# A decoder layer with experts: rows given to experts in blocks on demand

## The edit

Each expert owns blocks of 128 rows, opened when a token needs one: the first 16 experts of a group from the front of its buffer, the others from the back. So tile n is at the fixed place n. A row carries 256 features, its code and its expert's number (1088 bytes) in a single scatter per choice. The buffer is cleared piece by piece during stage one. Stage two reads each tile's expert from its first row; the tables are dropped. The first expert weights are loaded at the end of stage one. The combine has four buffers instead of two, and the adds and the store come one step later.

```diff
 # stage one, SyncE
-for c in range(NE // SLOTS):
-    sp.dma_start(clear[c, :, :], zeros).then_inc(list_clear, 16)
-for g in range(NGRP):
-    for k in range(KC):
-        sp.dma_start(xs_d[g][k].rearrange("(e n) d -> n e d", n=N)[0:P, :, :], blank[:, :, :].broadcast_to([P, E, P])).then_inc(list_clear, 16)
 def iteration(t):
...
+    clear_blocks(t.item(0))
+    if t.item(0) == NB:
+        sp.wait_ge(mixed, NB * NG)
+        for piece in range(PIECES):
+            load_next(sp, 0, piece)
+def clear_blocks(i):
+    first, last = clear_to(i - 1), clear_to(i)     # 4 blocks per end in 5 iterations, then 2, to TILES // 2
...
+    wait(sp, cleared, CLEAR * (i - FIRST_CLEAR))
+    for xs in xs_d:
+        for a, b in ((first, last), (TILES - last, TILES - first)):
+            sp.dma_start(xs[a * P:b * P, :].rearrange("(n p) d -> p n d", p=P),
+                         blank[:, :, :].broadcast_to([P, b - a, ROW])).then_inc(cleared, 16)
 # stage one, TensorE, job "rank"
 nc.tensor.matmul(o[:, 0:NE], before_b[:, :], hot_b[:, :, :]..., start=True, stop=False)
-last = nc.tensor.matmul(o[:, 0:NE], ones_b[:, :], picked[:, :], start=False, stop=True)
+nc.tensor.matmul(o[:, 0:NE], ones_b[:, :], picked[:, :], start=False, stop=True)
+last = nc.tensor.matmul(o[:, NE:2 * NE], ones_b[:, :], picked[:, :], start=True, stop=True)
 # stage one, VectorE
+beyond = rank >= blocks; rank_first = rank + first; opens = count > blocks
+opened = opens * sign; free_block = scan(same_end, opened)       # -> filled
 # stage one, GpSimd
+def open_blocks(b):      # waits filled; seven tensor operations of 128x64, one copy
...
+    steps.done(g.tensor_tensor(rows_of, beyond, step_first, ALU.mult))
...
+    g.tensor_tensor(rows_of, rank_first, rows_of, ALU.add).then_inc(rows_of_ready, 1)
+def token_rows(b):
...
+    nc.gpsimd.tensor_copy(xrow[p][:, :, 0:D], spread(x2[p][:, :], 1, SLOTS))
+    nc.gpsimd.tensor_scalar(xrow[p][:, :, CODE], code[:, :], float(b * P * SLOTS), None, ALU.add).then_inc(xrow_ready, 1)
 def scatter(b, s):
-    for what, j in SCATTERS[s]:                    # 8 half rows and 4 codes
+    for j in SCATTERS[s]:                          # 4 rows
+        nc.gpsimd.indirect_dma_start(
+            xs_d[j // TOPK][:, :], bass.IndirectOffsetOnAxis(ap=place[p][:, j:j + 1].bitcast(U32), axis=0),
+            xrow[p][:, j, :], None).then_inc(placed[p], 16)
 # stage one, VectorE, one iteration later than before
 def place_tokens(t):
+    dve.wait_ge(rows_of_ready, b + 1)
+    hot_rank = hot * rows_of; xrow[p][:, :, OWNER] = choice; rank_b = sum(hot_rank); place = rank_b * P
 # stage two, start
-    (tables from the counts: some 50 linked VectorE operations, stores and loads of spans_d and tab_d, 8 gathers of codes)
+for g in range(NGRP):
+    sp.dma_start(owners[0:1, g * TILES:(g + 1) * TILES, :],
+                 xs_d[g].rearrange("(n p) d -> p n d", p=P)[0:1, :, CODE:OWNER + 1]).then_inc(owners_in, 16)
+    (four VectorE operations pack the owners into tabs)
 # stage two, SyncE, each tile
-sp.reg_load(rows[q], firsts[0:1, n:n + 1])
-wait(sp, xgt_made, n - NX + 1)                     # NX = 10
-row = sp.snap(rows[q], min_val=0, max_val=E * N - P)
-for k in range(KC):
-    sp.dma_start(xg_s[q][:, k * P:(k + 1) * P], xs_d[g[0]][k][bass.ds(row, P), :]).then_inc(xg_in[q], 16)
-if b and b.live(2):
+wait(sp, to_made, n - NX + 1)                      # NX = 12
+sp.dma_start(xg_s[q][:, :], xs_d[g[0]][n % TILES * P:(n % TILES + 1) * P, :]).then_inc(xg_in[q], 16)
+if b and b.live(3):
...                                                # the store of acc0 waits for acc0_ready of this item
 # stage two, VectorE, each tile
+v.tensor_tensor(to[:, n % NTO:n % NTO + 1], xg_s[n % NX][:, CODE:CODE + 1], spare_no[:, n % SPARE:n % SPARE + 1],
+                ALU.max).then_inc(to_made, 1)
-if b and b.live(1):                                # part and acc0 of two buffers
+if b and b.live(2):                                # part and acc0 of four buffers
```

More of the change, by code:

```diff
@@ L161, in decoder_layer @@
     SPARE = 4
-    TA = -(-NT // (P * PACK)) * PACK
+    ROW = D + 16
+    CODE, OWNER = D, D + 1
     x2_d = nc.dram_tensor("x2_d", (N, D), F32).ap()
[L164 to L167, removed]
+    xs_d = [nc.dram_tensor(f"xs{g}_d", (TILES * P, ROW), F32).ap() for g in range(NGRP)]
+    y_d = nc.dram_tensor("y_d", (SPARE * P + N * SLOTS, D), F32).ap()
+    y_of_token = y_d[SPARE * P:SPARE * P + N * SLOTS, :].rearrange("(t s) d -> t (s d)", s=SLOTS)
     acc_d = nc.dram_tensor("acc_d", (N, D), F32).ap()
-    tab_d = nc.dram_tensor("tab_d", (P * TA // PACK,), I32).ap()
-    spans_d = nc.dram_tensor("spans_d", (3, P * TA), I32).ap()
     keep = ExitStack()
@@ L199, in decoder_layer, with load_next @@
         MOE_LOAD = 16 * PIECES
+        moe_at = -(-nc.sbuf_base // 32) * 32
+        moe = nc.alloc_sbuf_tensor_at("moe", [P, 3 * HALF, WCOL], F32, offset=moe_at)
+        moe_cols = moe[:, :, :].rearrange("p e n -> p (e n)")
+        thirds = [moe[:, n * HALF:(n + 1) * HALF, :] for n in range(3)]
+        moe_in = sem("moe_in")
+        def load_next(eng, n, piece):
+            g, half = divmod(n, 2)
+            if n and piece == 0:
+                eng.wait_ge(moe_in, n * MOE_LOAD)
+            load_experts(eng, thirds[(n + 1) % 3], half * HALF, *((g0, u0, d0), (g1, u1, d1))[g], moe_in, piece)
         with ExitStack() as one:
@@ L202, in sb @@
                 return tile(one, name, shape, dt)
-            wq_s, wk_s, wv_s = ([sb(f"{n}{h}", [P, KC, HD], F32R) for h in "hl"] for n in ("wq_", "wk_", "wv_"))
+            wqkv = sb("wqkv", [P, 3, 2, KC, HD], F32R)
+            qT = sb("qT", [P, 4, PAIRS, P])
+            kT = sb("kT", [P, 3, PAIRS, P])
+            v_s = [sb(f"v{p}", [P, HD]) for p in (0, 1)]
+            prob = [sb(f"prob{p}", [P, GH, P]) for p in (0, 1)]
+            split_s = sb("split_s", [P, KC * HD])
+            assert nc.sbuf_base == moe_at + 2 * HALF * WCOL * 4
+            wq_s, wk_s, wv_s = ([wqkv[:, n, h, :, :] for h in (0, 1)] for n in range(3))
             wo_s = [sb(f"wo_{h}", [P, PAIRS, D], F32R) for h in "hl"]
@@ L214, in decoder_layer @@
             own8, own_head = sb("own8", [P, XPC]), sb("own_head", [P, XHALF])
-            split_s = sb("split_s", [P, KC * HD])
             iota_e = sb("iota_e", [P, E])
[L217 to L220, removed]
+            code = sb("code", [P, SLOTS])
+            blank = sb("blank", [P, 1, ROW])
             xT_s = sb("xT_s", [P, KC, 2, P])
@@ L251, in decoder_layer @@
             x1b = [sb(f"x1b_{p}", [P, D]) for p in (0, 1)]
-            x2 = [sb(f"x2_{p}", [P, D]) for p in range(3)]
+            x2 = [sb(f"x2_{p}", [P, D]) for p in (0, 1)]
             x1T, x2T = sb("x1T", [P, KC, P]), sb("x2T", [P, KC, P])
@@ L257, in decoder_layer @@
             soft_sum, soft_inv = sb("soft_sum", [P, NGRP]), sb("soft_inv", [P, NGRP])
-            choice = sb("choice", [P, NGRP, TOPK])
+            choice = [sb(f"choice{p}", [P, NGRP, TOPK]) for p in (0, 1)]
             hot = sb("hot", [P, NGRP, TOPK, E])
@@ L261, in decoder_layer @@
             hot_rank = hot
-            list_row, rank_b = sb("list_row", [P, SLOTS]), sb("rank_b", [P, SLOTS])
-            list_first = sb("list_first", [P, SLOTS])
-            place, list_place = ([sb(f"{n}{p}", [P, SLOTS], I32) for p in range(3)] for n in ("place", "list_place"))
+            rank_b = sb("rank_b", [P, SLOTS])
+            place = [sb(f"place{p}", [P, SLOTS], I32) for p in (0, 1)]
+            xrow = [sb(f"xrow{p}", [P, SLOTS, ROW]) for p in (0, 1)]
+            ENDS = NGRP * 2
+            blocks, first, sign, opens, beyond, rank_first, new_first, step_first, rows_of = (
+                sb(n, [P, ENDS, HALF]) for n in ("blocks", "first", "sign", "opens", "beyond", "rank_first", "new_first",
+                                                 "step_first", "rows_of"))
+            opened, free_block, same_end = (sb(n, [P, ENDS, 1 + HALF]) for n in ("opened", "free_block", "same_end"))
             SC, T, XT, PV, JB = banks[0:2], banks[2], banks[3], banks[4], banks[5:8]
@@ L273, in decoder_layer @@
             consts = sem("consts")
-            list_clear = sem("list_clear")
+            cleared = sem("cleared")
             xT_in = sem("xT_in")
             x_in, cT_in, mask_in = ([sem(f"{n}_in{p}") for p in (0, 1)] for n in ("x", "cT", "mask"))
-            x2_out = [sem(f"x2_out{p}") for p in range(3)]
-            placed = [sem(f"placed{p}") for p in range(3)]
+            x2_out = [sem(f"x2_out{p}") for p in (0, 1)]
+            placed = [sem(f"placed{p}") for p in (0, 1)]
             scores = sem("scores")
@@ L298, in decoder_layer, with clear_to, clears_for @@
             W_IN = 12 * 16
[L299 to L302, removed]
+            PLACED = 16 * SLOTS
+            SCATTERS = [(), (), (0, 1), (2, 3)]
+            CLEAR = 16 * ENDS
+            FIRST_CLEAR, LEAD = -1, 5
+            def clear_to(i):
+                if i < FIRST_CLEAR:
+                    return 0
```

(154 more changed lines are left out.)

238 lines of the change are left out of this document (74 added, 164 removed).

## The computation

```python
x = layernorm(x + self_attention(x))            # 16 heads of 64, causal
x = layernorm(x + cross_attention(x, ctx, mask))  # 16 heads of 16, biases
for g in (0, 1):                                # 32 experts each, hidden 128
    w, e = top_k(softmax(x @ router[g]), 2)
    out[g] = sum_k w[k] * (silu(x @ wg[e[k]]) * (x @ wu[e[k]])) @ wd[e[k]]
x = layernorm(x + (out[0] * 2 + out[1] * 2) / 4)
```

## Where the time went without the edit

| | |
|---|---|
| profiled execution | 5304.91 us |
| its span | 5303.2 us |
| TensorE busy | 4697.5 us (89%) |
| VectorE / ScalarE / GpSimd busy | 3584.1 / 3457.3 / 3245.0 us |
| GpSimd, row scatters L508 | 1166.4 us, x1024 |
| GpSimd, code scatters L504 | 495.3 us, x512 |
| TensorE idle before L1148, waiting for `xg` | 208.8 us |
| moved by DMA | 480.83 MB |

### Its profile

How to read it: one execution, slowest core, us unless ns; L and a number is a source line. 1 busy time by engine, 2 the same in 40 slices (tenths; PEclk the granted TensorE clock), 3 DMA queues, 4 the chain that set the end, 5 groups by cost and what they waited for, 6 DMA issues and landing times. The chain is left out here.

```text
span 5303.2 us, 132801 instructions
## 1 busy us (share of the span) xinstructions
PE 4697.5 (89%) x38729; PEld 3994.0 (75%) x38729; DVE 3584.1 (68%) x17822; ACT 3457.3 (65%) x13512; POOL 3245.0 (61%) x3469
## 2 busy tenths in 40 slices
PE   2999999999999999999999999999389997777740
PEld 2888888888888888888888888888268885555530
DVE  1788788788788788788788788787423333333358
ACT  1778878878878778878778778778234443222233
POOL 1377777777777777777777777767645554333333
PEclk7999999999999999999999999999689999889875
DMA  8021111111121112111111112111275556666579
GB/s 146 26 40 41 42 40 41 43 40 41 42 40 42 42 40 41 42 40 41 42 40 41 42 40 42 42 40 38 69 228 162 159 166 218 194 198 193 187 256 360
DMA packets 496475, 480.83 MB, mean 91 GB/s; under 512 B 80708, under 2 KB 416583, under 8 KB 495272
## 3 DMA queue, kind: packets, MB, share of 16 engines
q1 hardware_dynamic: 360792, 255.61, 19.8%
q0 software_dynamic: 77056, 143.30, 7.9%
q10 hardware_dynamic: 57936, 73.42, 4.4%
HBM read 266.25 MB, written 205.80 MB: 89 GB/s over the span
## 5 line engine op out<-in xcount | busy, mean ns | idle before, releaser
L508 POOL DMA_INDIRECT xs_d<-x,place x1024 | 1166.4, 1139 | 258.7 <-issue 253.7
L1098 POOL DMA_INDIRECT y_d<-y,to x576 | 574.0, 996 | 691.7 <-DVE y L1289 684.3
L675 ACT ACTIVATE prob<-prob,negmax 128x128 f32<-128x128 f32 x2048 | 800.1, 399 | 156.0 <-DVE negmax L746 153.4
L675 ACT ACTIVATE xprob<-xprob,xnegmax 128x128 f32<-128x128 f32 x2048 | 794.2, 394 | 2.1 <-DVE xnegmax L746 2.1
L1289 DVE COPY y<-bank 128x256 f32<-128x256 f32 x576 | 244.5, 424 | 771.0 <-PE bank L1174 749.6
L470 POOL TENSOR_TENSOR yTl<-yT,yTh 128x256 fp32r<-128x256 f32 x512 | 383.1, 748 | 527.7 <-DVE yTh L893 516.2
L1156 PE MATMUL bank<-moe,xgT 128*128 x2304 | 634.5, 400 | 0.0
L504 POOL DMA_INDIRECT list_d<-code,list_place x512 | 495.3, 967 | 138.7 <-issue 138.7
L746 DVE CUSTOM_DVE_ANT_0 prob<-bank,causal 128x128 f32<-128x128 f32 x2048 | 470.5, 285 | 47.0 <-PE bank L614 40.9
L693 ACT COPY probT<-bank 128x512 f32<-128x512 f32 x512 | 300.3, 587 | 299.4 <-PE bank L624 298.4
L1186 ACT COPY xgT<-bank 128x256 f32<-128x256 f32 x576 | 215.1, 373 | 424.2 <-PE bank L1148 422.9
(11 more groups left out here) (230 smaller groups left out, 14506.1 us busy)
## 6 DMA issues: line engine op xcount, KB each, us to landing
xg<-xs_d SPq DMA_DIRECT2D x1152, 64.0 KB
rows<-y_d ACTq DMA_DIRECT2D x128, 256.0 KB
rows<-y_d SPq DMA_DIRECT2D x32, 1024.0 KB, 13.9
xT_s<-xT SPq DMA_DIRECT2D x128, 128.0 KB
x<-x SPq DMA_DIRECT2D x128, 128.0 KB, 2.1
cT<-cT SPq DMA_DIRECT2D x128, 128.0 KB
x_d<-x SPq DMA_DIRECT2D x128, 128.0 KB
xs_d<-x,place POOLq DMA_INDIRECT x1024
```

What stands on the lines that cost most here:

```text
L508: nc.gpsimd.indirect_dma_start(xs_d[j // TOPK][what][:, :], bass.IndirectOffsetOnAxis(ap=place[p][:, j:j + 1].bitcast(U32), axis=0), x2[p] ...
L675: last = nc.scalar.activation(dst[:, h, :], dst[:, h, :], ACT.Exp, bias=src_bias[:, h:h + 1], scale=-1.0, accum_out=acc[:, h:h + 1])
L1098: nc.gpsimd.indirect_dma_start(y_d[:, :], bass.IndirectOffsetOnAxis(ap=to[:, n:n + 1].bitcast(U32), axis=0), y_s[q][:, :], None).then_inc( ...
```

## Timing with the edit

Faster: a run takes 4.4% less time than it did.

The changed kernel takes 5075.92 us (median of 8 runs, 5062.82 to 5084.07) against 5311.23 us in the same comparison: 0.9557 of the time, 95% interval 0.9542 to 0.9572. The forecast was 5087 us, range 4995 to 5165. The kernel before took 5290.61 and 5295.53 us beside the experiments further down, so times of different comparisons agree only to some 20 us; differences of that size are read from the stretches of the traces.

A forecast was written before the change was run, and what follows sets the result against it. It took TensorE to bound the first stage, and waits the start, passage and combine, with SyncE's accumulator-dependent loads pacing the combine. Sum: 5310 - 66 + 6 - 38 - 125 = 5087 us, range 4995 to 5165.

The forecast's parts named there:

- Combine: Combine tiles: one fixed-address issue sends the first tile's load about 1.1 us sooner per pair, some 125 us saved over 256 tiles.
- The rest of the wait remains: Combine: SyncE's dependence on the accumulator of two tiles ago stays, with DMA already 0.61 busy; no further gain counted.
- Start: Kernel start: clears come after the second pair of x, removing most of VectorE's 73.1 us wait; 66 us saved.
- Passage: Last scatter to first expert product, 42 us: tables, code gathers and round trips go, scatters end earlier; -38 us.
- Stage one: TensorE's first stage: fewer scatters give nothing, one added small matmul per block costs about +6 us in 128 blocks.
- The opposite outcome: First stage held 2 us in each of 128 blocks and combine gives nothing: 5460 us; slower given chance 0.03.

## Review

### Why the prediction was right

The main cause of the gain is that SyncE spends less time on each tile load in the combine (123 of 230 us), with the clears at the start second (71 us). The kernel went from 5311.23 to 5075.92 us (0.9557, interval 0.9542 to 0.9572), and the profiled runs lost 123 us in the combine, 71 at the start and 44 at the passage to the experts, and took 10 more in stage one.

1. *Combine, forecast -125, measured -123.0 us (713.8 to 590.9).* The prediction said that SyncE must see an earlier accumulator before it issues the next loads, and that one issue at a fixed address in place of a register read and two issues would send the first tile's load out about 1.1 us sooner per pair of tiles. It was about 1.06: 1.94 us after the accumulation before, 0.88 after. With both the register read and the two loads put back into the changed kernel, and nothing else, the combine took 724.2 us, and the whole gain there was gone (5218 us in all). With two loads at fixed addresses it took 652.3, so the issue is worth some 61 us and the register read 72. With the combine's four buffers cut back to two and the adds and the store moved back a step, the kernel took 5076.26 us and the combine 584.1: this part of the change does not account for the gain. That part moves the adds and the store later by the same step, so the store's wait stands as close to the adds as it did. That the size came out within 2 us is partly luck. The forecast's 1.1 us per pair are 0.55 us a tile, 141 us over 256 tiles, of which it took 0.5 and some 125. The trace has only 94 us less idle time of TensorE; the other 29 us are the same work done in less time, as its mean granted clock rose from 0.90 to 0.97, and the sum had no term for that. The combine of the kernel before also took 696.0 us in a second trace, with only the clears moved, from where the gain would be 105.

2. *The rest of the wait remains: right.* TensorE still waits 70.8 us for tiles in 400 us of the combine (4400 to 4800 us). With the store, and so SyncE's wait, moved two steps (four tiles) later the kernel took 4938.8 us and TensorE waited for no tile. The prediction added that DMA was already 0.61 busy; that was no limit, as the share went to 0.76 and then 0.96 while the time fell from 2.66 to 2.20 to 1.69 us a tile (combine time over 268 tiles). The Trainium skill, "DMA: Bandwidth & Descriptors", section "Anatomy of one DMA — SWDGE (gpsimd) path", says, in its account of DMAs that GpSimd issues, that DMA engines do not wait on semaphores: a wait is done on the issuing sequencer before dispatch. The trace agrees for SyncE: in those 400 us SyncE stands 262.3 us before the accumulator's store, with the tile loads behind it.

3. *Start, forecast -66, measured -70.7 us.* VectorE, and TensorE with it, waited 73 us for the second pair of x, queued behind the clears. The kernel before with its clears issued after that pair, and nothing else changed, took 5217.51 us against 5290.61. Clearing much more in small pieces during stage one cost no visible wait: the profile shows the changed kernel moving 63 GB/s there instead of 41, with TensorE 3100 of 3100 us busy.

4. *Passage, forecast -38, measured -44.4 us.* It is the sum of three parts of the trace: the last scatter ends 18.0 us earlier behind the last x load, stage two starts 3.6 us sooner after that scatter, and the first product follows the stage's start by 7.6 us instead of 30.4. The 18.0 us fit the eight scatters fewer per block: in the kernel before the last 24 scatters run back to back, one every 1.26 us, and in the changed kernel the last eight; no run tried this alone. The 22.8 us belong to the dropped tables and the early weights together: with the weights loaded at the stage's start instead, the first product came 16.7 us later and the kernel took 5091.14 us. Early weights with the tables kept were not tried.

5. *Stage one, forecast +6, measured +9.6 us in 122 blocks,* 0.08 us a block. The forecast put it down to the added small matmul. In the trace the next matmul starts 0.029 us later because of it, 3.5 us in 122 blocks; the cause of the other 6 us is open. The opposite outcome, in which the longer placing chain from VectorE to GpSimd and back, with the clears, costs 2 us a block, did not come: rows are placed one iteration later than before, and TensorE was busy 3100 of 3100 us, VectorE 2607 and GpSimd 1734.

### What to carry to other kernels

Where one queue both stores results and loads what is needed next, each wait ahead of a store is a wait of the loads behind it: count the time from the signal to the load's landing (here 0.4 us to the issue, and from there 2.9 in the median), and compare it with the time until the load is needed. Shorten it with fewer issues and fixed addresses; better, move the store so far back that the loads behind it are not needed soon, even if the queue still waits for the signal (the combine took 453.2 us instead of 590.9 here). More buffers did not help while the store kept its distance to the adds. TensorE's clock adds to such a gain: with the waits gone its granted clock was 1.00 in the whole combine instead of 0.97, and the same work took 450.7 us of busy time instead of 485.1. And when a serial stretch is taken out, look at what ends second in it: here the weights, loaded late, would have taken back 17 of 44 us.

### What the runs showed of the hardware

- A tile load of 128 rows of 1088 bytes in one issue takes SyncE 0.32 us in the median while the first group's tiles run alone (3900 to 4200 us), and 0.46 in the combine (4400 to 4700 us), where ScalarE issues loads too. With the row number read into a register, the combine's 268 tiles lost another 72 us, 0.27 us a tile.
- DMA at 0.96 busy and 313 GB/s in the combine did not slow TensorE: it ran at a granted clock of 1.00 (the upper level, 2.4 GHz) and waited for no tile. Each tile load did land later, 4.0 us after its issue in the median instead of 2.9. The share of busy DMA had looked closer to a limit than it was.
- VectorE's multiply of `prob` by `inv` in stage one became longer, 850 ns instead of 751 in the mean over 512, although the instruction is the same and GpSimd is less busy. No cost of it shows, since TensorE is busy throughout. GpSimd now makes more plain operations on SBUF there (the copy of the row four times takes 1.04 us a block), and the multiply's times spread from 691 to 1196 ns between 1000 and 2000 us, where it took 691 to 946 before. The Trainium skill, "SBUF — State Buffer", section "SBUF: two separate sides", has a rule that could account for it: a VectorE operation with two inputs in SBUF and a GpSimd operation that reads SBUF lock one pair of ports against each other for a whole instruction. The spread fits it, but no run here took the GpSimd operations away. The rows before and after:

```profile
L756 DVE TENSOR_TENSOR prob<-prob,inv 128x512 f32<-128x512 f32 x512 | 384.3, 751 | 19.3
...
L830 DVE TENSOR_TENSOR prob<-prob,inv 128x512 f32<-128x512 f32 x512 | 435.3, 850 | 17.6
```
